# Clipping norms by a maximum over pairs, and writing zeros inside the first attention

### What does this kernel compute?

```python
def l2norm(t):
    return t / jnp.clip(jnp.linalg.norm(t, axis=-1, keepdims=True), 1e-12)
...
qkv = h @ wqkv
q, k, v = jnp.split(qkv, 3, axis=-1)
q, k, v = (to_heads(q), to_heads(k), to_heads(v))
q = l2norm(q) * qs
k = l2norm(k) * ksc
q, k = rotary_xpos(q, k)
o = local_attention(q, k, v)
...
buf = jnp.zeros((E, expert_capacity, Cc), x.dtype)
expert_inputs = buf.at[ei.ravel(), pos.ravel()].add(xr)
```

### What was edited?

The zeroing stage is gone. A smaller tile of zeros (614 instead of 2456 elements a partition) is filled by VectorE at the opening of the attention function, and SyncE stores it in 48 pieces spread over the steps of the first attention's first iteration. In the local projections the root is written beside a plane preset to 1e-12, and a maximum over the two planes, a `tensor_reduce`, takes the place of the `tensor_scalar` with `max`.

```diff
-def attention(nc, sem, tag, nk, page, qh, ql, kh, kl, vs, ident, ot):
+def attention(nc, sem, tag, nk, page, qh, ql, kh, kl, vs, ident, ot, zeros):
...
+        z = sb("z", [P, ZW], F32)
...
+                    if static(i, 0):
+                        sp.wait_ge(zeroed, 2)
+                        for dst in zeros[t::NS]:
+                            sp.dma_start(dst, z[0:dst.shape[0], 0:dst.shape[1]]).then_inc(zeros_out, 16)
...
+            sp.wait_ge(zeros_out, 16 * len(zeros) + 1)
...
             dve.memset(mpart[:], -3e38)
+            dve.memset(z[:], 0.0).then_inc(zeroed, 1)
             dve.memset(m[:].bitcast(F32), 0.0)
...
+ZW = E_ * ROWS * D // P // 32
...
-        nr = sb("nr", [P, 2, NB], F32)
+        nr = sb("nr", [P, 2, 2, NB], F32)
+        cl = sb("cl", [P, 2, NB], F32)
...
-                act.activation(nr[:, u], ss[:, u], ACT.Sqrt).then_inc(nr_done, 1)
+                act.activation(nr[:, u, 0], ss[:, u], ACT.Sqrt).then_inc(nr_done, 1)
...
+            act.wait_ge(nr_set, 2)
...
+            dve.memset(nr[:], 1e-12).then_inc(nr_set, 1)
+            dve.wait_ge(nr_set, 2)
...
-                link(dve.tensor_scalar(nr[:, u], nr[:, u], 1e-12, None, ALU.max), clip, n + 2)
-                link(dve.reciprocal(rn[:, u], nr[:, u]), inv, n + 2)
+                link(dve.tensor_reduce(cl[:, u], nr[:, u].rearrange("p j n -> p n j"), AX, ALU.max), clip, n + 2)
+                link(dve.reciprocal(rn[:, u], cl[:, u]), inv, n + 2)
...
-def clear_buffers(nc, sem, ein, xps, kT, ve):
...
+def zero_targets(ein, xps, kT, ve):
+
+    flat = ein.rearrange("r c -> (r c)").rearrange("(p w) -> p w", p=P)
+    targets = [flat[:, w:w + ZW] for w in range(0, E_ * ROWS * D // P, ZW)]
+    for b in range(B):
+        for xp in xps:
+            targets.append(xp[b * PADS:b * PADS + 1, :])
+        targets.append(ve[b * PADW:b * PADW + P, :])
+        for g in range(PAIRS):
+            targets.append(kT[b * INNER + g * P:b * INNER + (g + 1) * P, 0:P])
+    return targets
...
-        clear_buffers(nc, sem, ein, xp, lkT, lve)
-
...
-        attention(nc, sem, "B_", 1, 1, qh, ql, kh, kl, vs, d["ident"], ot)
+        attention(nc, sem, "B_", 1, 1, qh, ql, kh, kl, vs, d["ident"], ot,
+                  zero_targets(ein, xp, lkT, lve))
...
-        attention(nc, sem, "G_", GRP, PAGE, qh1, ql1, kh1, kl1, vs1, d["ident"], ot)
+        attention(nc, sem, "G_", GRP, PAGE, qh1, ql1, kh1, kl1, vs1, d["ident"], ot, [])
```

More of the change, by code:

```diff
@@ L300, in attention @@
         cleared = sem(tag + "cleared")
+        zeroed, zeros_out = sem(tag + "zeroed"), sem(tag + "zeros_out")
         o_done, o_out = sem(tag + "o_done"), [sem(f"{tag}o_out{i}") for i in range(2)]
@@ L1518, in local_projections @@
         v_done, a_tab, r_tab = sem(tag + "v"), sem(tag + "atab"), sem(tag + "rtab")
+        nr_set = sem(tag + "nrset")
         clip, inv = sem(tag + "clip"), sem(tag + "inv")
```

### Where does the old version spend its time?

How to read it: one execution, slowest core, us unless ns; L and a number is a source line. 1 busy time by engine, 2 the same in 40 slices (tenths; PEclk the granted TensorE clock), 3 DMA queues, 4 the chain that set the end, 5 groups by cost and what they waited for, 6 DMA issues and landing times. The chain is left out here.

```text
span 5011.4 us, 81656 instructions
## 1 busy us (share of the span) xinstructions
PE 4076.1 (81%) x25124; PEld 2698.4 (54%) x25124; DVE 3075.9 (61%) x5238; ACT 2481.1 (50%) x4350; POOL 1584.9 (32%) x2184
## 2 busy tenths in 40 slices
PE   4799999950999996556999999668699796769889
PEld 2444444440999996223444444346466675646666
DVE  1688778631445442556887878369555448955555
ACT  1377677820555442222776767424355453335454
POOL 1232233215000002201111111148788106768710
PEclk9699899975999998785998999879899898989999
DMA  7322232032212112345222222234454103344421
GB/s 230 44 34 32 34 47 42 12 111 101 87 51 71 70 51 66 113 130 67 45 46 44 44 46 46 79 119 131 153 156 135 57 26 122 119 147 152 126 73 42
DMA packets 324544, 413.75 MB, mean 83 GB/s; under 512 B 40860, under 2 KB 233837, under 8 KB 320364
## 3 DMA queue, kind: packets, MB, share of 16 engines
q1 hardware_dynamic: 277100, 261.76, 16.4%
q0 software_dynamic: 42496, 143.54, 13.5%
q10 hardware_dynamic: 4608, 4.20, 0.2%
HBM read 252.31 MB, written 156.19 MB: 82 GB/s over the span
## 5 line engine op out<-in xcount | busy, mean ns | idle before, releaser
L600 DVE TENSOR_REDUCE G_mpart<-G_pm 128x1 f32<-128x512 f32 (+3 forms) x1024 | 618.7, 653 | 205.2 <-PE G_pm L489 197.8
L600 DVE TENSOR_REDUCE B_mpart<-B_pm 128x1 f32<-128x512 f32 (+3 forms) x1024 | 618.6, 653 | 156.9 <-PE B_pm L489 149.0
L579 ACT ACTIVATE G_p<-G_psc 128x1024 f32<-128x1024 f32 (+1 forms) x576 | 532.6, 976 | 150.8 <-PE G_psc L526 149.2
L579 ACT ACTIVATE B_p<-B_psc 128x1024 f32<-128x1024 f32 (+1 forms) x576 | 532.4, 977 | 131.5 <-PE B_psc L526 129.5
L489 PE MATMUL G_pm<-G_ks,G_qs 48*128 48x512 f32 (+3 forms) x1664 | 459.3, 417 | 111.6 <-DMA G_ks<-G_one 58.3
L489 PE MATMUL B_pm<-B_ks,B_qs 48*128 48x512 f32 (+3 forms) x1664 | 453.5, 410 | 75.0 <-DMA B_ks<-B_one 42.0
L489 PEld LDWEIGHTS G_pm<-G_ks,G_qs 48*128 48x128 f32 x1664 | 248.6, 209 | 426.8 <-DVE G_mpart L600 212.0
L1849 POOL TENSOR_SCALAR J_pr<-J_pr,J_rc 128x256 f32<-128x256 f32 x512 | 463.8, 918 | 39.9 <-DVE J_rc L1987 37.5
L489 PEld LDWEIGHTS B_pm<-B_ks,B_qs 48*128 48x128 f32 x1664 | 242.1, 201 | 385.0 <-DVE B_mpart L600 216.3
L504 PE MATMUL G_po<-G_p,G_v 128*32 128x512 f32 (+3 forms) x2560 | 319.5, 580 | 0.1
L526 PE MATMUL G_psc<-G_qs,G_ks 50*128 50x512 f32 (+3 forms) x1280 | 300.2, 409 | 9.1 <-issue 6.5
(11 more groups left out here) (302 smaller groups left out, 8031.9 us busy)
## 6 DMA issues: line engine op xcount, KB each, us to landing
J_v<-lve SPq DMA_DIRECT2D x64, 520.0 KB, 3.8
J_k<-lkT SPq DMA_DIRECT2D x64, 512.0 KB, 5.0
lve<-I_v SPq DMA_DIRECT2D x64, 260.0 KB
lqT<-I_tT SPq DMA_DIRECT2D x64, 256.0 KB, 2.4
lkT<-I_tT SPq DMA_DIRECT2D x64, 256.0 KB, 2.8
J_q<-lqT SPq DMA_DIRECT2D x64, 256.0 KB, 3.8
ein<-Z_z SPq DMA_DIRECT2D x8, 1228.0 KB
E_xin<-ein POOLq DMA_DIRECT2D x8, 1152.0 KB, 6.1
```

Source lines behind the costliest of these rows:

```text
L579: act.activation(p[:, t % PSLOTS, 2 * pr:2 * pr + 2, span(t)], psc[:, 2 * pr:2 * pr + 2, span(t)], ACT.Exp, scale=SC).then_inc(e_done[pr], 1)
L600: dve.tensor_reduce(mpart[:, heads[0] % 2, a:z, qb, kc], pm[slots[e]][:, 0:len(heads) * w].rearrange("p (h k) -> p h k", k=w), AX, ALU.max ...
```

### How fast was the old version?

| what | value |
|---|---|
| time, median of 3 runs | 5019.87 us (5015.64 to 5037.9) |
| profiled execution: its own time / its span | 5012.95 us / 5011.4 us |
| PE busy | 4076.1 us (81%) |
| DVE busy | 3075.9 us (61%) |
| ACT busy | 2481.1 us (50%) |
| POOL busy | 1584.9 us (32%) |
| mean granted TensorE clock | 0.896 |

### What did the forecast say?

The prediction took the zeroing stage to bound the start, and VectorE and GpSimd the local projections, with GpSimd alone bounding them afterwards. Sum: 5020 - 32 + 3 - 70 = 4921 us, 8 times in 10 between 4893 and 4960 us.

### Did it help?

Run time went down by 2.4%.

The kernel now takes 4899.97 us (median of 4 runs, 4883.12 to 4908.89) against 5028.89 us for the kernel before (4 runs, 5015.64 to 5039.04). The ratio is 0.9758, with a 95% interval of 0.9725 to 0.9792. By the medians the kernel is 128.9 us shorter. The profiled execution took 4895.7 us, its span is 4894.2 us: 117.2 us less than the span before. The profiled execution of the kernel before, 5012.95 us, was a little shorter than each of its four timed ones; what follows is read from the two profiles.

A forecast was written before the change was run, and what follows sets the result against it.

The forecast's parts named there:

- a reduction over 32 elements: Local projections, in place of the clip: estimated not to wait for GpSimd and to take no longer than the reciprocal's 0.25 us.
- The start: Kernel start, without the zeroing stage: projections' first memset near 2 us instead of 34.37 us, about 32 us saved.
- the 3 us that the prediction let the stores cost: First attention's first iteration: stores delaying rows of maxima, with a small fill on VectorE in each attention, give 3 us back.
- one or two: SyncE's queue in the first attention's first iteration: a row of maxima waits behind one or two of 48 stores at most.
- The projections: Local projections: VectorE offers some 107 us, GpSimd only its 86.0 us idle before its products; 70 us counted as saved.
- the two starts: Local projections: some 10 us of GpSimd's 86.0 us idle time lies at the two starts; small gaps also stay.
- The new bound: Local projections after the change: GpSimd works back to back, two products of 1.76 us and the addition, about 6 us a tile.

### Why was the prediction right, and which of its terms were off?

The measured 4899.97 us lie within the predicted range of 4893 to 4960 us, 21 us below the predicted 4921 us. The prediction counted 99 us; the two profiles lie 117.2 us apart, the medians 128.9 us.

**The main cause.** Most of the time came from the clip, which had been waiting for GpSimd. With the new clip alone the kernel took 4940.64 us against 5029.31 us, ratio 0.9817; with the zeros moved alone it took 5013.91 us, ratio 0.9969. That the clip waited, and for what, was shown by halving GpSimd's addition under the old clip: the clip fell from 2.18 to 1.15 us on average without being touched, and the kernel took 71.5 us less than with the zeros moved alone. As predicted, a reduction over 32 elements does not wait: 0.188 us on average, at most 0.191 us in 64. In the profiled executions the clip's part is 85.8 us of the 117.2 us. The wait did not cost time everywhere: in the 14 tiles in which the old clip met GpSimd's products and lasted about 1.0 us, a tile took 5.98 us, as with the new clip; in nearly all others it met the addition and took 2.2 to 2.3 us, GpSimd then sat idle for 1.8 us until VectorE had scaled the tile (`qn`), and a tile took 7.80 us. The new clip put all tiles at the short step. Whether an old clip that is made to meet the products would do as well was not tried.

The Trainium skill, page "SBUF — State Buffer", section "Who interferes with whom", says that VectorE's second pair of SBUF ports is shared with GpSimd as an exclusive lock, held for a whole instruction; that `tensor_scalar` can take that pair; that a VectorE instruction with two SBUF inputs contends with GpSimd's reads; and that on this chip `tensor_reduce` never does. The traces agree: the old clip ended 0.03 us after GpSimd's addition, the product with two SBUF inputs took 1.22 us where it began ahead of GpSimd's and 2.46 us where it began during the addition, and the reduction stayed at 0.19 us. Whether the same `tensor_scalar` would wait with its input in PSUM was not tried.

**The start: 32 us predicted, 32.0 us found.** The projections' first memset moved from 34.37 to 2.37 us. Of the 3 us that the prediction let the stores cost, the first attention's first iteration shows 0.5 us, although the stores stood up to 14 in a row and not one or two as the prediction had it: the next other transfer on that queue came some 12 us after the last of them. The timed gain of the zeros alone is smaller (15.4 us by the medians, 1.5 to 30 us by the interval, which just leaves out the 31.5 us of the traces). The traces show no place where the rest is lost: with and without the zeros, on one chip, the first attention took 873.8 and 878.6 us from its first memset to its last fold of maxima. What the runs do show is how far executions of one kernel spread, and with what: the kernel before took from 4997.78 us at a mean granted TensorE clock of 0.900 (1 is 2.4 GHz) to 5053.96 us at 0.881, and the kernel with the new clip alone, which had no slow rhythm in its trace, from 4909.04 us at 0.903 to 4969.07 us at 0.886. In the traces the first attention took 849.1 us at 0.91 in the kernel before and 873.8 us at 0.87 with the zeros moved alone. Whether the old clip's two rhythms, which differ by 1.82 us a tile, add to the spread, and whether they fall differently with the zeros moved, is open, since each kernel was profiled once.

**The projections: 70 us predicted, 85.8 us found; this term was mis-sized.** The prediction took GpSimd's 86.0 us of idle time as the most that could be won, and then struck off some 10 us for the two starts and more for small gaps. That step failed: the trace counts those 86.0 us in 49 waits, of which the two starts make 0.52 us each and the other 47, all in the slow rhythm, 1.8 us each; in all they went to 0.7 us. It was also read from an execution in which 14 tiles already ran in the fast rhythm; where the old clip kept the slow rhythm through both layers, as with the zeros moved alone, the two layers took 108.1 us more than with the new clip alone.

**The new bound: about 6 us a tile predicted, 5.98 us found, but for another reason.** The prediction let GpSimd's two products cost 1.76 us each by themselves. That figure is the mean of a product of about 1.25 us and one of about 2.27 us that waits for VectorE's product. With VectorE's product halved, GpSimd's mean fell from 1.77 to 1.51 us and the two layers took 29.5 us less. The tile is bound by the turns of two engines: 2.40 + 2 x 1.25 us on GpSimd and 1.22 us on VectorE make 6.1 us, or 6.0 us with the 1.09 us by which VectorE's product outlasted the addition in the tile read.

### What carries over to other kernels?

A long duration can be a wait: here an instruction on 16 elements took 2.24 us, because it waited. Set the end of such an instruction beside the ends of the other engine's instructions, and compare the shortest with the median duration of the same form (0.53 and 2.24 us for the old clip). Where instructions of VectorE and GpSimd are seen to take turns, count a tile as their sum across both engines (6.1 us here, 5.98 us measured), and choose for small steps a form that doesn't join them (0.19 us for the reduction). Before pricing idle time as a gain, see in how many waits of which length it comes, and whether the stage kept one rhythm throughout.

### What did the runs show of the hardware that was not expected?

With the same instructions, the turns of two engines settled into either of two steady rhythms: 7.80 us a tile where GpSimd's product began 0.07 us ahead of VectorE's, 5.98 us where VectorE's began first, by 0.25 to 0.79 us. The first held through both layers in one execution with the old clip (all but the first and last step of a layer) and through most of them in another's; the new clip showed steps of 5.98 us in both layers of the profiled execution. In the fast rhythm the old clip still lasted until the end of GpSimd's product, about 1.0 us, and the tile was no longer for it.
